# Cross-attention with an expert FFN: scores for row maxima six units ahead instead of eight, values projected in two other banks, one VectorE operation at the end of a tile

## What was changed

The masked scores run six units ahead (`AHEAD`), the loop starts at `n = -2` and ends at 26 instead of 24. The values are projected in `bM0` and `bO`, two chunks before the first transposed scores and two behind them; the wait for all values moves from `scores` to `pv`. `LATE` starts at unit 26 and its order is new. In a tile, `w*b2 + row` is made by `add_bias` ahead of the tile's output matmuls, and `finish` is one operation on the bank.

```diff
--- before.py
+++ after.py
@@ -51,9 +51,9 @@
 
 STAGES = (
 
-    ("place", 20), ("x2", 12), ("stats", 12), ("lgu", 12), ("weight", 20), ("slot", 20), ("aggr", 12), ("var", 12), ("nmtr", -4),
-    ("nmT", -4), ("osb", 5), ("attr", 9), ("attT", 9), ("pow", 13), ("otr", 6), ("wo", 10), ("lg", 14), ("max", 14),
-    ("nmg", 14), ("which", 14), ("gexp", 15), ("column", 15), ("running", 15), ("rank", 19), ("scatter", 21), ("nmp1", -5), ("rden", 7),
+    ("place", 20), ("x2", 12), ("stats", 12), ("lgu", 12), ("weight", 20), ("slot", 20), ("aggr", 12), ("var", 12), ("nmtr", -2),
+    ("nmT", -2), ("osb", 5), ("attr", 9), ("attT", 9), ("pow", 13), ("otr", 6), ("wo", 10), ("lg", 14), ("max", 14),
+    ("nmg", 14), ("which", 14), ("gexp", 15), ("column", 15), ("running", 15), ("rank", 19), ("scatter", 21), ("nmp1", -3), ("rden", 7),
     ("att", 7),
 )
 
@@ -68,21 +68,21 @@
 FILL_FIRST = 8
 FIRSTS = (1, 2, 4, E)
 XB_SLOTS = 3
-LATE_FROM = (B - LAG) * NG
+AHEAD = 6
+LATE_FROM = UNITS - AHEAD
 TURN = (0, 2, 1, 3)
 
 
 LATE = [(step.split(":")[0], int(step.split(":")[1])) for step in """
-    x2:3 scores:24 lgu:3 stats:3 pv:22 place:1 exp:24 aggr:3 pv:23 slot:1 var:3 weight:1 weight:2 nmtr:7 exp:25 attr:4
-    rank:2 sel:24 place:2 osb:5 scores:26 slot:2 sel:25 nmT:7 pv:24 attT:4 exp:26 pow:3 otr:5 pv:25 exp:27 sel:26 lg:3
-    rden:5 wo:4 max:3 att:5 scores:28 sel:27 x2:4 lgu:4 pv:26 stats:4 exp:28 which:3 attr:5 scatter:1 aggr:4 pv:27
-    column:3 var:4 exp:29 running:3 nmg:3 rank:3 osb:6 place:3 scores:30 slot:3 sel:28 attT:5 otr:6 gexp:3 exp:30 wo:5
-    sel:29 weight:3 pv:28 rden:6 exp:31 x2:5 sel:30 att:6 pv:29 stats:5 attr:6 lgu:5 aggr:5 sel:31 pv:30 attT:6 var:5
-    wo:6 pow:4 pv:31 x2:6 lgu:6 scatter:2 osb:7 lg:4 stats:6 max:4 aggr:6 which:4 otr:7 nmg:4 column:4 gexp:4 var:6
-    running:4 pow:5 rank:4 rden:7 weight:4 att:7 scatter:3 lg:5 attr:7 place:4 max:5 slot:4 attT:7 which:5 nmg:5
-    column:5 wo:7 gexp:5 running:5 pow:6 rank:5 x2:7 place:5 scatter:4 stats:7 lg:6 aggr:7 max:6 var:7 which:6 slot:5
-    weight:5 column:6 pow:7 lgu:7 running:6 nmg:6 rank:6 gexp:6 scatter:5 lg:7 place:6 max:7 slot:6 which:7 weight:6
-    column:7 nmg:7 running:7 gexp:7 scatter:6 rank:7 place:7 weight:7 slot:7 scatter:7
+    lg:3 scores:26 weight:2 max:3 which:3 nmtr:7 pv:24 nmg:3 exp:26 column:3 pv:25 running:3 exp:27 otr:5 sel:26 wo:4
+    nmT:7 rank:2 rden:5 gexp:3 sel:27 scores:28 x2:4 att:5 pv:26 stats:4 exp:28 lgu:4 pv:27 aggr:4 place:2 var:4
+    exp:29 attr:5 slot:2 sel:28 rank:3 weight:3 place:3 osb:6 scores:30 slot:3 sel:29 attT:5 pv:28 exp:30 pow:4 otr:6
+    exp:31 pv:29 sel:30 lg:4 rden:6 wo:5 max:4 att:6 sel:31 pv:30 x2:5 lgu:5 attr:6 stats:5 which:4 scatter:2 pv:31
+    aggr:5 attT:6 column:4 var:5 wo:6 running:4 osb:7 nmg:4 rank:4 x2:6 gexp:4 lgu:6 otr:7 pow:5 stats:6 place:4
+    aggr:6 scatter:3 slot:4 rden:7 lg:5 att:7 max:5 attr:7 var:6 which:5 weight:4 attT:7 column:5 pow:6 nmg:5
+    running:5 wo:7 gexp:5 rank:5 scatter:4 lg:6 x2:7 max:6 stats:7 place:5 aggr:7 which:6 var:7 slot:5 weight:5 pow:7
+    column:6 lgu:7 running:6 nmg:6 scatter:5 rank:6 lg:7 gexp:6 max:7 place:6 which:7 slot:6 weight:6 column:7 nmg:7
+    running:7 scatter:6 gexp:7 rank:7 place:7 weight:7 slot:7 scatter:7
 """.split()]
 
 
@@ -101,7 +101,7 @@
 
         bank = [stack.enter_context(nc.psum_tensor(f"bank{i}", [P, 512], F32)) for i in range(8)]
         bS, bT, bO, bOT, bM0, bM1 = bank[0:2], bank[2:4], bank[4], bank[5], bank[6], bank[7]
-        bK, bQ, bV = (bO, bM0), (bOT, bM1), bT
+        bK, bQ, bV = (bO, bM0), (bOT, bM1), (bM0, bO)
         bH, bY, bX = bank[0:2], bank[2:4], bank[4:6]
 
 
@@ -618,7 +618,7 @@
                                          accum_out=sg[:, b:b + 1]).then_inc(sg_ok, 1)
                 seen[name] += 1
 
-            for n in range(-NG, LATE_FROM):
+            for n in range(NG - AHEAD, LATE_FROM):
                 if n >= 0:
                     probabilities(n)
                 if n == 0:
@@ -816,11 +816,10 @@
                 if i + 2 < NC:
                     norm_in(i + 2)
             dve.wait_ge(bias_in, 48)
-            for n in range(-NG, LATE_FROM):
-                if n + LAG * NG < UNITS:
-                    row_max(n + LAG * NG)
-                if n < 0:
-                    values(n + NG)
+            for n in range(NG - AHEAD, LATE_FROM):
+                row_max(n + AHEAD)
+                if n + AHEAD - NG < NC:
+                    values(n + AHEAD - NG)
                 for name, b in due(n):
                     after(name, b)
             for name, b in LATE:
@@ -864,16 +863,24 @@
                     dve.wait_ge(up_ok, t - 1)
                 nc.vector.tensor_copy(xsT[:, t % 2, :], bX[t % 2][:, 0:P]).then_inc(xsT_ok, 1)
 
-            def finish(t):
+            def add_bias(t):
 
                 if t == 0:
                     dve.wait_ge(bias_e_in, 32)
+                if t >= E:
+                    dve.wait_ge(w_in[t], 48)
+                if t >= 2:
+                    dve.wait_ge(fin_ok, t - 1)
+                nc.vector.scalar_tensor_tensor(yb[:, t % 2, :], b2t[:, t, :], gt[:, t, R_W:R_W + 1], gt[:, t, 0:D],
+                                               ALU.mult, ALU.add).then_inc(yb_ok, 1)
+
+            def finish(t):
+
+                dve.wait_ge(yb_ok, t + 1)
                 dve.wait_ge(down_ok, t + 1)
-                nc.vector.tensor_tensor(yb[:, t % 2, :], bY[t % 2][:, 0:D], b2t[:, t, :], ALU.add).then_inc(yb_ok, 1)
-                dve.wait_ge(yb_ok, t + 1)
                 if t >= FR:
                     dve.wait_ge(stored[t % FR], 16 * (t // FR))
-                nc.vector.scalar_tensor_tensor(fin[:, t % FR, :], yb[:, t % 2, :], gt[:, t, R_W:R_W + 1], gt[:, t, 0:D],
+                nc.vector.scalar_tensor_tensor(fin[:, t % FR, :], bY[t % 2][:, 0:D], gt[:, t, R_W:R_W + 1], yb[:, t % 2, :],
                                                ALU.mult, ALU.add).then_inc(fin_ok, 1)
 
             normalise(0)
@@ -899,6 +906,8 @@
                         normalise(t + 2)
                     if t + 1 < end:
                         transposed(t + 1)
+                    if t < end:
+                        add_bias(t)
                     if t > first:
                         finish(t - 1)
 
@@ -945,7 +954,9 @@
 
             def project_values(i):
                 pe.wait_ge(wv_in, 16)
-                if i >= 2:
+                if i < 2:
+                    pe.wait_ge(rest_ok, 2 * NC - 1)
+                else:
                     pe.wait_ge(vaug_ok, i - 1)
                 for k in range(CB):
                     last = mm(bV[i % 2][:, tok(k)], cT[:, tok(i * CB + k)], wv_s[:, :], start=True, stop=True)
@@ -971,6 +982,8 @@
 
                 b, g = unit(u)
                 pe.wait_ge(sel_ok, u + 1)
+                if u == 0:
+                    pe.wait_ge(vaug_ok, NC)
                 if g == 0 and b >= 1:
                     pe.wait_ge(osb_ok, b)
                 for r in range(G):
@@ -1030,7 +1043,6 @@
                     pe.wait_ge(nmT_ok, b + 1)
                 if u == 0:
                     pe.wait_ge(select_ok, 2)
-                    pe.wait_ge(vaug_ok, NC)
                 if u >= 2:
                     pe.wait_ge(exp_ok, u)
                 for r in range(G):
@@ -1092,15 +1104,15 @@
                     mm(rooms(b)[:, 384:384 + E], onesb[:, :], earlier[:, b, :], start=False, stop=True).then_inc(rank_ok, 1)
                 seen[name] += 1
 
-            for n in range(-NG, LATE_FROM):
-                if n % 2 == 0 and n + LAG * NG < UNITS:
-                    masked_scores(n + LAG * NG)
-                if n < 0:
-                    project_values(n + NG)
-                    if n == -1:
-                        first_logits()
-                elif n % 2 == 0:
+            for n in range(NG - AHEAD, LATE_FROM):
+                if n % 2 == 0:
+                    masked_scores(n + AHEAD)
+                if n >= 0 and n % 2 == 0:
                     scores(n)
+                if n + AHEAD - NG < NC:
+                    project_values(n + AHEAD - NG)
+                if n == -1:
+                    first_logits()
                 if n == 2:
                     pe.wait_ge(vzero_ok, 1)
                 if n >= 2:
@@ -1142,7 +1154,7 @@
                     if t > first:
                         u = t - 1
                         if u >= 2:
-                            pe.wait_ge(yb_ok, u - 1)
+                            pe.wait_ge(fin_ok, u - 1)
                         for c in range(FC):
                             pe.wait_ge(silu_ok, FC * u + c + 1)
                             last = mm(bY[u % 2][:, 0:D], hT[:, u % 2, c, :], w2_of(u)[:, c * D:(c + 1) * D], start=c == 0, stop=c == FC - 1)
```

## The program it belongs to

```python
# per sequence: x, ctx are (8, 128, 128); 16 heads of 8
xn = layernorm(x)
q, k, v = xn @ W_q, ctx @ W_k, ctx @ W_v + b_v
s = einsum('bihd,bjhd->bhij', q, k) / sqrt(8)
s = where((j < i) | (i == 0) & (j == 0), s, -inf)
x = x + einsum('bhij,bjhd->bihd', softmax(s), v).reshape(B, S, 128) @ W_o + b_o
xn = layernorm(x)
gate = softmax(xn @ Wg + bg)                 # 8 experts
e, w = argmax(gate), max(gate)
x = x + w * (silu(xn @ W1[e] + b1[e]) @ W2[e] + b2[e])   # 128 -> 512 -> 128
```

## Baseline

| | us |
|---|---|
| median of 3 runs (lowest, highest) | 118.97 (118.67, 119.23) |
| profiled execution, its own time | 118.62 |
| its span in the profile | 116.6 |
| busy: PE, VectorE, ScalarE, GpSimd | 91.7, 73.9, 55.2, 69.1 |
| mean granted TensorE clock | 0.958 |

### One profiled run, no edit

One profiled execution on the slowest core, in us unless ns is written; L12 is line 12 of the kernel. 1 busy time (PEld: TensorE's weight loads), 2 busy tenths in 40 slices (PEclk: granted clock), 3 DMA queues, 4 the chain that ended last, 5 costly groups with the idle time before them and its releaser, 6 DMA issues.

```text
span 116.6 us, 3243 instructions
## 1 busy us (share of the span) xinstructions
PE 91.7 (79%) x1053; PEld 63.6 (55%) x1061; DVE 73.9 (63%) x303; ACT 55.2 (47%) x155; POOL 69.1 (59%) x143
## 2 busy tenths in 40 slices
PE   0498998689899998989887898435948999999800
PEld 0273544359465564646454564213337999999700
DVE  3446778877476767696969555888344757664510
ACT  1463453750447474656456574426006474747300
POOL 5499869800178686667589779887200345545460
PEclk9999999999999999999999999955799999999995
DMA  2935415423368393999999910010175777700010
GB/s 67 261 100 144 124 45 142 111 74 90 93 239 274 91 366 111 381 388 235 311 370 372 325 68 23 29 46 23 46 177 153 222 226 212 188 34 15 11 42 9
DMA packets 22689, 18.18 MB, mean 156 GB/s; under 512 B 2402, under 2 KB 19716, under 8 KB 22672
## 3 DMA queue, kind: packets, MB, share of 16 engines
q1 hardware_dynamic: 21040, 16.44, 45.6%
q0 software_dynamic: 640, 1.07, 2.6%
q10 hardware_dynamic: 992, 0.46, 1.4%
HBM read 9.36 MB, written 5.72 MB: 129 GB/s over the span
## 4 chain that ended last, share of the span: by engine, by line
PE 36%; DVE 22%; POOL 19%; issue 11%; DMA 6%; ACT 3%; DVEq 0%; POOLq 0%
PE bank L1138 10%; PE bank L1148 8%; DVE nmx L704 7%; POOL pt L471 5%; PE bank L961 4%; POOL rows_out L487 4%; PE bank L965 3%; POOL rstd L406 2%; DMA xt<-in_x_dram 2%; POOL rows L480 2%; PE bank L977 2%; DMA rows_out<-rows,slot 2%; DVE xn L680 2%; ACT pt L595 2%; PE bank L1021 2%
## 5 line engine op out<-in xcount | busy, mean ns | idle before, releaser
L471 POOL TENSOR_SCALAR_AFFINE_SELECT pt<-pt 128x512 f32<-128x512 f32 x32 | 20.3, 634 | 15.6 <-ACT pt L595 15.6
L595 ACT ACTIVATE pt<-bank 128x512 f32<-128x512 f32 x32 | 18.1, 598 | 20.4 <-PE bank L1042 20.4
L704 DVE TENSOR_REDUCE nmx<-bank 128x4 f32<-128x512 f32 x32 | 21.2, 684 | 9.6 <-PE bank L965 9.6
L503 POOL DMA_INDIRECT out_dram<-work_room,gt x12 | 11.8, 979 | 19.2 <-DVE work_room L876 18.9
L641 ACT ACTIVATE work_room<-bank,b1t 128x128 f32<-128x128 f32 x48 | 13.7, 369 | 14.5 <-PE bank L1138 14.5
L977 PE MATMUL bank<-pt,vaug 128*32 128x128 f32 x256 | 13.5, 285 | 0.9 <-POOL pt L473 0.6
L961 PE MATMUL bank<-maskS,identb 128*128 128x512 bf16 x25 | 9.1, 383 | 3.2 <-DVE nmx L704 2.7
L487 POOL DMA_INDIRECT rows_out<-rows,slot x8 | 8.3, 1042 | 2.4 <-issue 2.4
L1138 PE MATMUL bank<-xsT,w1t 128*128 128x128 f32 x64 | 8.6, 277 | 0.9 <-DVE xsT L865 0.9
L984 PE MATMUL bank<-maskS,identb 128*128 128x512 bf16 x30 | 8.8, 437 | 0.6 <-DVE slot L794 0.6
L1039 PE MATMUL bank<-nmT,select_h 64*128 64x128 bf16 x128 | 8.9, 217 | 0.1
(11 more groups left out here) (152 smaller groups left out, 200.3 us busy)
## 6 DMA issues: line engine op xcount, KB each, us to landing
rows_out<-work_room SPq DMA_DIRECT2D x8, 528.0 KB, 4.1
w1t<-in_L_ffn_W_dram SPq DMA_DIRECT2D x8, 256.0 KB, 5.3
w2t<-in_L_ffn_W_dram SPq DMA_DIRECT2D x8, 256.0 KB, 6.0
keys_room<-in_L_ffn_W_dram SPq DMA_DIRECT2D x8, 256.0 KB, 3.3
keys_room<-kpart SPq DMA_DIRECT2D x24, 64.0 KB, 2.1
qst<-qpart SPq DMA_DIRECT2D x21, 64.0 KB, 2.0
xt<-in_x_dram SPq DMA_DIRECT2D x4, 128.0 KB, 3.5
b2t<-in_L_ffn_b_dram SPq DMA_DIRECT2D x1, 512.0 KB, 5.4
```

The lines of the kernel that those rows point to most:

```text
L471: link(nc.gpsimd.affine_select(out=pt[:, n % 4, :, :], in_=pt[:, n % 4, :, :], compare_op=ALU.is_gt, fill=0.0, base=0, pattern=[[0, G], [1 ...
L595: nc.scalar.activation(flat(pt[:, n % 4, :, :]), bT[n % 2][:, :], ACT.Exp, scale=SCALE).then_inc(exp_ok, 1)
L704: nc.vector.tensor_reduce(nmx[:, b, g * G:(g + 1) * G], bS[u % 2][:, :].rearrange("p (h j) -> p h j", h=G), AX_X, ALU.max, negate=True).th ...
```

## Forecast, written ahead of the run

TensorE was taken to bound the unit and tile stages, GpSimd the stretch between. Terms 0.37 + 0.3 + 0.5 + 0.33 = 1.5 us, less 0.1 us, gave 117.6 us, range 116.8 to 118.6 us.

## On the chip

Change in run time: -1.1%.

The changed kernel took 117.48 us (median of 20 runs, 116.27 to 118.22) against 118.52 us (20 runs, 117.92 to 119.88); the ratio is 0.9886 with a 95% interval of 0.9859 to 0.9913, a gain of 1.35 us; the medians are 1.04 us apart. A second set of six runs beside 17 of before on another occasion gave 0.9827 (0.9770 to 0.9883), a gain of 2.05 us. Medians here are over all runs, ratios leave out runs over 1.5% above the fastest of their kernel.

The account below looks back on a forecast made before the run.

Parts of the forecast that it names:

- GpSimd's tail: Late units: power of batch row 4 (0.57 us) before the last two selects shortens what GpSimd does last by about 0.5 us.
- the limit of the unit stage: Unit stage: TensorE sets the limit, though not always, busy 2.88 us of 4.00 at the start, 5.00 of 6.00 late.
- the 2 us at the first exponential: Start of the unit stage: first exponential about 2 us sooner, but no gain of 2 us, TensorE's total work being the same.
- The waiting at the start: TensorE at 25.65 us: the wait of 0.37 us for a row maximum goes.
- The moved pair: One pair of masked scores moves into the late units, where 1.00 us of 6.00 is idle: 0.3 us gained.
- strongest way to a slower kernel: Unit stage: `nmT` waits of 0.2 us in seven batch rows, `bO` values 0.5 us; 0.4 us slower, 119.4 us.
- The end of a tile: Last matmuls to last two stores: bias sum of 0.30 us and hop of 0.03 us leave the path, 0.33 us gained.
- waits on the expert rows: Deduction of 0.1 us, because the gains of the unit stage may overlap with these waits.

Follow-up runs that it names:

- the tile part alone: Kernel before with only the end of a tile changed (bias sum made ahead, one operation on the bank): 117.97 us against 118.88 us, ratio 0.9954.

## Afterwards

### Why the prediction was right, and which of its steps were not

The forecast was 117.6 us, in a range of 116.8 to 118.6 us, from four terms: 0.37 us of waiting gone at the start, 0.3 us for a pair of masked scores moved to the late units, 0.5 us on GpSimd's tail and 0.33 us at the end, less 0.1 us. It came to 1.4 us; measured were 1.35 us (117.48 us against 118.52 us in the medians, ratio 0.9886 with an interval of 0.9859 to 0.9913). That the total came out so near is in part luck. The 117.6 us were counted down from 118.97 us, the median of three runs; 20 runs put the kernel before at 118.52 us, and the medians are 1.04 us apart (1.35 us is the gain by the ratio, which leaves out the highest runs). And two of the terms were off in opposite directions, while an effect that the forecast didn't name took part of the gain.

**The main cause: TensorE has one pair of masked scores less to do before the units start to flow, and waits less there.** From 22.5 us to the transposed scores of unit 2 the kernel before took 9.84 us, 8.76 of them busy; the changed kernel, in a trace whose clock stayed at 1.00 there, took 8.30 us, 7.61 of them busy. That is 1.15 us of work less and 0.39 us of idle time less, 1.54 us in all. GpSimd's select of unit 2 starts 1.59 us sooner and that of unit 22 still 1.77 us sooner: between the two both kernels keep pace. They keep it although TensorE waits more in the changed kernel, from 32 to 72 us 2.4 us in four places for VectorE's `raw` against 0.5 us in two places before, so TensorE, which the forecast called the limit of the unit stage, is not the only one. How much of the lead reaches the end hangs on the late order, as told below: in the low runs 1.3 us with the new one and 0.5 us with the old, beside 0.45 us for the end of a tile. Not the first exponential as such: with all value projections put back ahead of it, the first select came 1.18 us later than in the changed kernel (30.68 against 29.50 us, in two traces that both had a fall of the clock at that place), and the one run at a high clock took 116.42 us against 116.3 us. The new place of the first logits ahead of the masked scores was not tried at eight units ahead, so its share of the lead is read from the traces alone. The forecast said rightly that the 2 us at the first exponential are no gain of 2 us.

**The waiting at the start, 0.37 us: right in size, by a path only partly foreseen.** TensorE was busy 3.63 of 4.00 us from 24 to 28 us before, and 4.00 of 4.00 after, so that wait is gone. But a new wait of 0.45 us for a row maximum came at 30.22 us, ahead of the transposed scores of unit 2, and two of 0.17 and 0.21 us went from there together with the moved pair. It is the sum of these and some small gaps that gives 0.39 us.

**The moved pair, 0.3 us: mis-sized.** The forecast gave 0.3 us to a pair of masked scores that moves from the start into idle time of the late units. The pair takes most of the 1.15 us off the start and comes back late. From unit 22's select to the last one it was 9.43 us in the kernel before with only the new end of a tile, and 9.76 us with the change, so it costs 0.33 us there and the net is 0.8 us, not 0.3. It costs so little only because of the new late order, which puts the scores of unit 26 ahead of the transpose for batch row 7. With the old order TensorE waited 0.84 us there for the row maxima, and in a trace of that order (with the power moved up as in the change) that kept full clock the last select came at 70.69 us and not at 69.74 us. With the old order in the changed kernel the least run took 117.12 us against 116.3 us, which is 0.5 us of gain in the units and not 1.3. Most runs were worse: medians of 119.67 and 120.15 us, the latter with a ratio of 1.0124 (1.0073 to 1.0174) to the kernel before, and in the trace of each set a fall of the clock somewhere between 64 and 70 us. The third trace of that order, with the power moved, had the same wait of 0.84 us and no such fall, so why the clock fell stays open. The forecast's strongest way to a slower kernel was 0.2 us of waiting for `nmT` in each of seven batch rows and 0.5 us because the values in `bO` hold up the first products. In the changed kernel TensorE waits 0.29 us, once, for the cast ahead of the transpose of the maxima, and the first products follow the transposed scores of unit 2 without a wait. What is real of that path is the single wait of 0.84 us with the old late order; the new order shortens it.

**GpSimd's tail, 0.5 us: this step failed.** The forecast took the 0.57 us power of batch row 4, moved from behind the last select to before the last two, off GpSimd's tail. From the last select to the last scatter it is 9.62 us before and 9.58 us after. This is the timeline of GpSimd in the changed kernel, a scatter straight behind the last select's memset and one behind a power:

```profile
70.79 0.10 POOL L473 MEMSET pt<- 1x4 f32 x1
70.84 0.62 POOL L471 TENSOR_SCALAR_AFFINE_SELECT pt<-pt 128x512 f32<-128x512 f32 x1
71.52 0.09 POOL L473 MEMSET pt<- 1x4 f32 x1
72.26 1.03 POOL L487 DMA_INDIRECT rows_out<-rows,slot  x1 [0.65 <-issue]
73.33 0.57 POOL L480 TENSOR_TENSOR rows<-ve,nhalf 128x1 f32<-128x1 f32 x1
74.09 1.03 POOL L487 DMA_INDIRECT rows_out<-rows,slot  x1 [0.19 <-issue]
```

Behind a select the scatter starts after 0.65 us of issue, behind a power after 0.19 us: the power had stood where issue time would have passed anyway. From the last select to the first scatter behind it that leaves 0.1 us (1.43 us against 1.52 us). The move alone, made in the changed kernel with the old late order, left the least run at 117.12 us. In the changed kernel the power, moved back together with VectorE's next two steps, cost 0.9 us in the least run (117.18 us against 116.28), but through VectorE, which waited 1.24 us for the power with the work of two batch rows behind it. The Trainium skill (PSUM — Partial Sum Buffer, Engine vs sequencer instructions) says that VectorE's queue is strictly first in, first out; the trace agrees, with this wait of 1.24 us.

**The end of a tile, 0.33 us: right, a little small.** The bias sum ahead of the output matmuls, with one VectorE operation at the end, alone gave 0.45 us in the runs at the highest clock (117.6 us against 118.05 us), ratio 0.9954 (0.9922 to 0.9987), and taken out of the change it cost 0.43 us. In the middle TensorE's pace per tile stayed at 1.9 us, so the part pays once, behind the last matmuls.

**Less 0.1 us for waits on the expert rows: right, a little small.** The last scatter comes 1.49 us sooner than in the kernel with only the new end of a tile, the first store 1.30 us sooner: 0.19 us are lost between them.

**Not foreseen: the clock.** The full gain is 1.75 us, 118.05 to 116.3 us, between the low runs at the highest mean clock. In one of the two traces of the changed kernel (a run of 117.35 us) the granted clock fell to 0.50, the 1.2 GHz level, from 28.3 to 31.7 us; eight value matmuls took 2.08 us there and 1.16 us at the 2.4 GHz level, and the select of unit 2 came 1.09 us later than in the other (116.28 us). That took the total back towards the forecast. It is not settled how much of it the change brings on. Of eight traces of kernels with six units ahead four show the fall between 28 and 33 us and four don't, the same changed kernel once each way; the two traces at eight units ahead don't show it. Runs of the kernel before at a mean clock near 0.946 exist too (118.5 to 119.8 us), but none of those was traced, so where its clock fell is open.

### What to carry to other kernels

When one instruction order serves two streams at a distance, a shorter distance takes the work of the difference out of the start and puts it at the end. Look at whether the end has an idle engine for it and, above all, at which in-order step there now waits for the stream that has come closer: the same shift was worth 1.3 us with one order and 0.5 us with another in their best runs, and most runs with the second order were slower than the kernel before. An operation moved off a chain of issues is only worth what it doesn't hide, so read the idle time of its follower in both positions before counting its duration.

### What the runs showed that I had not expected

- The clock fell at 28 us after a stretch in which TensorE was busy 4.00 us of 4.00, in one trace of the change and not in the other, which was just as busy. The Trainium skill (TensorE: Matmul & The Clock Gate, Part 1: The HAM clock gate) ties the 1.2 GHz level to an idle engine; this fall doesn't agree with that, and the trace decides. The fall at 64.3 us with the old late order came after less work, 2.46 us busy of 4.00 from 60 to 64 us, against 3.08 us in the same stretch of the change. But that order with the power moved up had the same 2.46 us of 4.00 and kept its clock at 1.00, so idle time alone doesn't settle it there either.
- A long fall is cheap where TensorE isn't needed. The kernel with the old late order and the power moved up took 117.16 us at a mean clock of 0.940, its trace at half clock from 74.1 to 84.4 us, where GpSimd's scatters set the pace, and 117.12 us at 0.967. A mean clock tells little without its place.
- The same instructions of the unit stage differed by 0.57 us at the last select between two traces (71.78 us before, 71.21 us with the tile part alone). Beside GpSimd's select of unit 22 the cast to `nmp` took 0.63 us in one and 0.16 us in the other:

```profile
62.55 0.63 DVE L722 CAST nmp<-nmx 128x16 bf16<-128x16 f32 x1
```

```profile
62.40 0.16 DVE L722 CAST nmp<-nmx 128x16 bf16<-128x16 f32 x1
```

The comparison `onehot` just ahead took 0.65 us in the first and 0.15 us in the second, and the sum `earlier` between them 0.16 and 0.48 us; `att` started 0.61 us later in the first. What lengthened them was not tried. The profiled run of before, 118.62 us, stands by just that much above its lowest runs of about 118.05 us, so a lead read against it at the last select is too large by half a microsecond.
